# Two attention layers and two FFN layers on one core: a values product in one slot or in two

### What does this kernel compute?

```
q = (x @ Wq)...; k, v = (x @ Wkv)...            # 8 heads of 64
attn = softmax(q * scale @ k.T)                 # 512 x 512 for each head
out = attn @ v                                  # the values product
proj = einsum('bhtd,hde->bhte', out, Wo) + bo
return einsum('bhte,bth->bte', proj, scores)    # scores: the gate, top 3 of 8 heads
```

### What does the change do?

The loop over slots in TensorE's part looks in every slot at two entries of `pv`, its own and that of the slot before. The quarters 0 and 1 are computed in the table's slot, the quarters 2 and 3 in the next one, in both cases as the last work of the slot.

```
-                    if u in p.at.pv and runs(phase, p.at.pv[u]):
-                        for c in range(NT):
-                            pv_step(phase, n, p.at.pv[u], c)
+                    for half in range(2):
+                        if u - half in p.at.pv and runs(phase, p.at.pv[u - half]):
+                            for c in (2 * half, 2 * half + 1):
+                                pv_step(phase, n, p.at.pv[u - half], c)
```

### What does the profiler show before the change?

The page is one execution under the profiler, slowest core; times in us unless marked ns, Lnnn a source line. Parts: engine busy times, 40 slices in busy tenths (PEclk is TensorE's granted clock), DMA queues, the critical chain, the costliest instruction groups (busy, mean ns, idle before and its releaser), DMA issues.

```text
span 1162.4 us, 18294 instructions
## 1 busy us (share of the span) xinstructions
PE 1085.8 (93%) x6268; PEld 762.1 (66%) x6268; DVE 843.5 (73%) x1737; ACT 811.5 (70%) x1941; POOL 424.9 (37%) x337
## 2 busy tenths in 40 slices
PE   7659898898999989899999999999999999999998
PEld 5546575665756657566776766677676767767665
DVE  6886977969788697886666766666776667666553
ACT  3356766766767667667868786786878678687774
POOL 7774838658295683940201002020100202020000
PEclk9799999999999999999999999999999999999999
DMA  4023433334333334243344333433444343344431
GB/s 127 0 64 93 102 84 91 83 84 100 91 84 96 88 92 100 69 107 84 90 104 109 93 87 96 107 93 96 110 101 102 89 111 90 89 110 108 122 97 43
DMA packets 74702, 107.15 MB, mean 92 GB/s; under 512 B 18008, under 2 KB 25200, under 8 KB 74608
## 3 DMA queue, kind: packets, MB, share of 16 engines
q1 hardware_dynamic: 74608, 105.97, 37.2%
HBM read 20.19 MB, written 2.36 MB: 19 GB/s over the span
## 4 chain that ended last, share of the span: by engine, by line
PE 65%; DVE 14%; ACT 11%; POOL 5%; issue 3%; SPq 1%; DMA 0%; DVEq 0%; POOLq 0%; ACTq 0%
PE heads_out L1742 15%; PE turned L1727 14%; PE scores L1719 8%; PE scores L1720 7%; ACT probs L981 5%; PE side L1757 5%; DVE s_o L1392 4%; DVE neg_max L1255 3%; ACT probs_t L987 3%; PE misc L1670 3%; POOL a_prod L578 2%; PE misc L1672 2%; PE misc L1671 2%; PE side L1787 1%; PE side L1798 1%
## 5 line engine op out<-in xcount | busy, mean ns | idle before, releaser
L1255 DVE TENSOR_REDUCE neg_max<-scores 128x1 f32<-128x512 f32 x512 | 343.9, 678 | 175.1 <-PE scores L1720 173.8
L987 ACT ACTIVATE probs_t<-turned 128x512 f32<-128x512 f32 x512 | 309.1, 604 | 181.6 <-PE turned L1727 179.7
L981 ACT ACTIVATE probs<-scores,neg_max 128x512 f32<-128x512 f32 x512 | 357.1, 697 | 85.2 <-DVE neg_max L1255 83.3
L1727 PE MATMUL turned<-ident,probs 128*128 128x128 f32 x2048 | 314.9, 277 | 30.8 <-ACT probs L981 29.5
L1727 PEld LDWEIGHTS turned<-ident,probs 128*128 128x128 f32 x2048 | 249.7, 141 | 114.8 <-ACT probs L981 60.9
L1719 PE MATMUL scores<-k_lo,q_rows 128*128 128x512 f32 x512 | 252.3, 493 | 1.6 <-DMA k_twice<-k_hi 0.9
L1742 PE MATMUL heads_out<-probs_t,v_sb 128*64 128x512 f32 x1008 | 230.2, 598 | 0.0
L1720 PE MATMUL scores<-k_twice,q_rows 128*128 128x512 f32 x512 | 205.5, 401 | 0.0
L779 POOL TENSOR_TENSOR scale<-gate,recip 128x8 f32<-128x8 f32 x63 | 13.6, 216 | 407.8 <-DVE recip L1263 407.8
L1742 PEld LDWEIGHTS heads_out<-probs_t,v_sb 128*64 128x64 f32 x1008 | 66.8, 136 | 118.3 <-issue 117.5
L1719 PEld LDWEIGHTS scores<-k_lo,q_rows 128*128 128x128 f32 x512 | 99.1, 194 | 60.1 <-issue 55.5
(11 more groups left out here) (225 smaller groups left out, 1465.7 us busy)
## 6 DMA issues: line engine op xcount, KB each, us to landing
q_rows<-q_hi SPq DMA_DIRECT2D x126, 256.0 KB, 3.8
k_twice<-k_hi SPq DMA_DIRECT2D x252, 128.0 KB, 2.4
q_rows<-q_lo SPq DMA_DIRECT2D x126, 128.0 KB, 3.9
scale_t<-scale_rows SPq DMA_DIRECT2D x126, 128.0 KB, 2.9
scale_rows<-scale_turned SPq DMA_DIRECT2D x126, 2.0 KB
out_dram<-x_all SPq DMA_DIRECT2D x7, 256.0 KB, 2.4
gate_t<-gate_turned SPq DMA_DIRECT2D x64, 12.0 KB
x_all<-in_L_attn_a_x_dram SPq DMA_DIRECT2D x2, 256.0 KB, 3.2
```

The lines of the kernel that those rows point to most:

```text
L981: nc.scalar.activation(probs[:, u % 4, :], scores[u % 3][:, :], ACT.Exp, bias=neg_max[:, u:u + 1], accum_out=row_sum[:, u:u + 1]).then_inc ...
L987: nc.scalar.activation(probs_t[:, h % 4, :, t * P:(t + 1) * P], turned[u % 2][:, :].rearrange("p (c q) -> p c q", c=NT), ACT.Copy)\
L1255: nc.vector.tensor_reduce(neg_max[:, u:u + 1], scores[u % 3][:, :], AX.X, ALU.max, negate=True)\
L1727: last = nc.tensor.transpose(tile_of(turned[u % 2], c), probs[:, u % 4, c * P:(c + 1) * P], ident[:, :])
```

### What were the times without the change?

| | before |
|---|---|
| time, median of 3 runs | 1164.74 us (1164.24 to 1165.35) |
| profiled execution: its own time, its span | 1164.09 us, 1162.4 us |
| TensorE matmuls (PE) busy | 1085.8 us, 93% |
| VectorE (DVE) busy | 843.5 us, 73% |
| ScalarE (ACT) busy | 811.5 us, 70% |
| GpSimd (POOL) busy | 424.9 us, 37% |
| values matmuls (L1742) | 1008 records, mean 598 ns |
| TensorE waits for ScalarE's probabilities (L981) | 29.5 us, 29 times |

### What did the forecast say?

The prediction took TensorE to bound the kernel, tightly in the second half and loosely in the first. From 1164.7 us, +7 for the second half and -2 for the first gave about 1170 us, range 1162 to 1176.

### Faster or slower?

Change in run time: +3.3%.

The changed kernel takes 1202.88 us, median of 3 runs (1200.51 to 1205.74), against 1164.74 us before: ratio 1.0329, 95% interval 1.0301 to 1.0358. It is slower by 38.1 us, far above the forecast of 1170 us and its range.

A forecast was written before the change was run, and what follows sets the result against it.

The forecast's parts named there:

- +7 us for the half of the kernel that TensorE bounds: Second half: 31 pairs at 0.25 us add 8 us, less perhaps 1 us of waits saved.
- -2 us for the other half: First half: the same +8 us for entries and exits, against about 10 us of waits saved by smoothing.
- TensorE bounds the second half, and only loosely the first: TensorE is busy 67.37 of 68 us in a second-half stretch, 62.96 of 68 in a first-half one.
- Each division costs one more entry into and exit from a block: Around each pair's values block: entering costs about 0.17 us, leaving about 0.08, together 0.25 us; +8 us in each half.
- smoothing saves a third of the waits: First half: shorter blocks keep ScalarE and VectorE supplied, saving a third of the waits, about 10 us.
- Waits that the division makes: Anywhere in the kernel: the sum held no term for added waits, only entries, exits and waits saved.
- a later end of the values product: After the values product: costs nothing, as its scaling comes three slots later in most places.
- strongest case for the other side: First half: halving levels bursts of waits, -20 against +16, about 1161 us; faster by over 0.2% had chance 0.18.

### Why was the prediction wrong?

It forecast 1170 us (1162 to 1176); the kernel took 1202.88 us, against 1164.74 before. The direction was right and the size was not: it had +7 us for the half of the kernel that TensorE bounds, where eight periods alone grew by 31.1 us, and -2 us for the other half, where six periods grew by 3.8 us. The main cause was not among its terms.

**The main cause of the measured outcome** is lost cover. Each values product had been a block of 3.65 us of TensorE. While it ran, two things came ready that the next slot's first work needs: the K rows of pair 2, which come at the end of ten transfers issued one behind the other by SyncE (slot 14), and the maximum that VectorE computes only after layer b's softmax batch (slot 28). The change leaves only the first half, 1.94 us, ahead of that work and puts the second half, whose data is ready, behind it in TensorE's fixed order. In the eight periods that TensorE bounds this made 12.2 us of waits for the K rows where there had been none, and 10.1 us for the probabilities where there had been 0.4: 22 us of waits; TensorE's idle time there grew by 21.2 of the 31.1 us that these periods grew by, and the rest is busy time. With only pair 0's product divided, the kernel took 1185.36 us and had the first of these waits alone; with all but pair 0's divided, 1180.92 us and the second alone; with pairs 0 and 2 whole and the other two divided, 1172.32 us and neither. With every product still divided, but over the slot before and its own, so that both halves stand ahead of the next slot's work, both waits vanished in these periods, and the kernel took 1187.15 us.

**TensorE bounds the second half, and only loosely the first: right.** Before the change it was busy 532.1 of the 537.2 us of the eight periods behind 537 us, and 390.6 of the 424.2 us of the six ahead of them. Loosely does not mean for nothing: with the products divided over the slot before, those six grew by 9.5 us.

**Each division costs one more entry into and exit from a block, 0.25 us, 16 us in all: right as a cost, and somewhat small.** TensorE's busy time grew by 19.7 us; in the kernel that divides over the slot before, the TensorE-bound periods give 0.32 us a division, and 63 of them 20 us. The rows show the entry as 0.53 us from the transposes to the values matmuls against 0.36 us from the transposes to the scores. The values matmuls use half of the array's columns each, side by side, and the matmuls around them the whole array. The step from the transposes into another product with 64 columns (L1818, 636.89 to 637.42 us of the kernel before) also takes 0.53 us. The Trainium skill, page "TensorEngine Tiling (Array Packing)", section "Key Properties", says that changing the tiling mode drains TensorE; the trace agrees in so far as the step into such a block is 0.17 us longer, though no run here tells the drain from another cost of the same switch.

**In the first half smoothing saves a third of the waits, about 10 us, and 1 us in the second: this is one step that failed.** In the six periods from 112 to 540 us the waits for the probabilities fell from 22.1 to 20.0 us and those for the v copies from 7.8 to 5.9 us, so 4 us were saved, and the K rows took 1.3 us back. Against that stood 6.1 us more busy time, and the six periods took 3.8 us longer. The third was not read from any row; it was a guess on top of them. In the second half there was only 0.4 us of waits for the probabilities to save.

**Waits that the division makes were put at nothing, without a reason: this is the step that failed most.** The sum had a term for entries and exits and one for waits saved, and none for waits added; in the eight periods they were 22 us. The prediction asked what a later end of the values product would delay (its scaling; no wait for it is seen in the changed kernel), and how the engines' queues would be smoothed. It did not ask what an earlier start of the next slot would demand. Its own strongest case for the other side was a faster kernel; the case that happened, waits in the half where TensorE had none, was not among its ways out. The trace of before had half of what was needed: the K rows' last transfer was issued at 652.12 and the scores began at 654.83 us, 2.71 us later. How long the release takes, 2.5 us, is read from the waits of the changed kernel, but the 2.4 us that the page of before gives as the median from issue to landing of a K transfer is near it. The slack was 0.2 us, behind a block that ends 1.7 us sooner when it is halved. The other slack, from the maximum to the transposes in slot 28, was 0.2 us too (1.72 us against 1.55).

A second reading failed during the experiments. An earlier projection of K was the obvious repair, and moving it one slot earlier left the time at 1203.97 us: SyncE's queue was full until 2 us after K was ready. Moving two scale transfers behind K's gave 5.3 us back (1197.59 us), so the place in the queue counts. But the issues came 1.1 us earlier in most periods and the waits fell by 0.5 us only, because the time from the last issue to the release grew from 2.5 to 3.0 us.

Dividing over the slot before made the six periods of the first half 9.5 us longer, dividing over the slot behind only 3.8 us. Of the 5.7 us between them, 2.9 us are busy time of TensorE, and there the granted clock differs: it stood at 0.50 in six places of about 3.4 us in the one and in three in the other (the kernel before: five). Over the four kernels with every product divided, the busy time of that stretch is 394.7, 394.1, 396.7 and 399.6 us with none, one, three and six such places, so an estimate from these is a little under 1 us each. The other 2.9 us are idle time. Against dividing over the slot behind, the waits for the bank's scaling are 2.5 us more and those for the v copies 3.6 us more, and those for the probabilities and for the K rows 1.5 and 1.3 us less.

Not settled: why these kernels have more or fewer such places of the lower clock; and why one K transfer's issue took 1.4 or 1.6 us in two of the eight periods, not 0.6, where K's transfers were moved ahead.

### What carries over to other kernels?

A long block of independent matmuls in a fixed order is also the place where latencies are hidden. Before it is divided, list what the instructions right behind it wait for, and take each one's slack from the trace: time of release against time of start. If the slack is smaller than the part that moves away, the difference comes back as a wait, once a period. If such a block must be divided, divide where the slack is, or put both parts ahead of the consumer, and count one more switch into and out of the block (0.32 us here) for each division. Here no division gained anything: the cheapest that was tried, two products of four, took 7.7 us more than none.

### What did the runs show that was not expected?

The queue that issues the transfers was full for longer than a transfer takes. One issue on SyncE's queue took 0.6 us most of the time, so the ten in a row kept the queue for 6.8 us in most periods (7.2 in the one shown), against 2.4 us from issue to landing of the median K transfer. The Trainium skill, page "DMA: Bandwidth & Descriptors", section "Issuing engines are not separate DMA queues", calls the time to initiate a DMA usually small beside the DMA itself. For a single one that holds here (0.6 against 2.4 us); ten on one queue add up. Issuing sooner did not help in full either: with the K transfers ahead of the scale's, they took 3.1 us and not 2.3 us from issue to landing in the period compared, and the 16 DMA engines were full for 2 us (a share of 1.03 against 0.59).

A saved wait was also not a saved microsecond. With K projected a slot earlier the waits for K fell by 3.2 us in the second stretch, TensorE's busy time rose by 2.6 us, and the stretch took 568.1 us in place of 568.3 us.
